# Query side of a fused attention and experts kernel: matrices' product ahead of the transposes, maxima in 64-row halves, and the last two steps of z on GpSimd

## The chip, the cores and the metric

The kernel runs on one NeuronCore of a Trainium2 chip. The metric is the device time of one execution in microseconds (us). Three runs of the kernel before gave 746.2, 748.6 and 752.27 us; their median is 748.6.

## The reference, cut to what matters

Two layers follow one another on `x` of 32 batches x 64 channels x 512 positions: attention, a quantised feed-forward, a second (linear) attention, and a mixture of experts. The change touches only the query half of the second attention:

```python
qh = jnp.einsum('bcn,oc->bon', q, Wq).reshape(b, HEADS, DIM_HEAD, -1)   # q: layer norm of x
qh = jax.nn.softmax(qh, axis=-2) * SCALE                                # over the 64 of one head
out = jnp.einsum('bhde,bhdn->bhen', context, qh)                        # context: from the key half
out = jnp.einsum('bcn,oc->bon', out.reshape(b, HIDDEN, -1), Wo) + bo[None, :, None]
norm = jnp.maximum(jnp.sqrt(jnp.sum(out * out, axis=1, keepdims=True)), 1e-12)
return out / norm * g * np.sqrt(DIM)                                    # added to x
```

The kernel has folded `context` and `Wo` of each batch into one matrix `M` ahead of this stage, so that one product of `M` with the normalised queries gives `out`.

## The kernel before, in words

`x` stays in SBUF as 16 tiles of 128 rows (two batches of 64 channels) by 512 positions. Stages follow one another, each a block with its own instruction list on every engine; the stage here is `query_side`, from about 443 to 681 us of the span. It walks through 64 **slots** g = 4t + c: tile t, quarter c of its positions (128 positions, for both batches). Every engine has its instructions written out in one loop over g, and works them off in that order; semaphores join them. What one slot's queries go through takes several slots:

- TensorE, `queries` (L1541): three pairs of f16 products, each with the two batches in the two 64-row halves of the array, into one of two PSUM buffers `psQ`.
- VectorE (L1378): the negated maximum of each head, 2 x 8 values for each position, into `mq` (two blocks of 32 columns, of which 8 are filled).
- TensorE, `shift` (L1548): `mq` transposed into `psR`; ScalarE (L1485) copies that to `mT`.
- TensorE, `fold` (L1554): one pair of products adds the maxima to `psQ`, `mT` against an indicator `ind`, with 32 rows of the array each.
- ScalarE, exponentials (L1472) from `psQ` to `eq`; VectorE sums them (L1384) and takes the reciprocals (L1387); GpSimd multiplies them in (L1453) into `qn`.
- TensorE, `turn` (L1563): eight f32 transposes of `qn` into the single buffer `psX`; ScalarE (L1479) copies that to `qT`. The turn stands two slots behind the fold.
- TensorE, `out` (L1573): for a whole tile, the product of `M` with `qT`, in two halves, one in the slot with c = 3 and one in the next slot with c = 0. ScalarE makes `y` and the squares (L1490, L1492); in the slot with c = 1 TensorE sums the squares over channels (L1595); ScalarE makes logarithm (c = 1) and inverse norm `inv` (L1502, c = 2).
- VectorE (L1392, c = 3): z = min(inv, 1e12) * y in one instruction. GpSimd (L1448, c = 3): x + z.

VectorE also makes the low half of the next tile's normalised x (L247) and the mean and variance of finished tiles (L1398); GpSimd makes the normalised x (L233) and its high half (L240).

ScalarE's order within a slot g is fixed: exponentials of g - 1, then the copy of the turn of g - 3, then the copy of the shift of g:

```python
if is_slot(g - 1):
    exponentials(g - 1)
if is_slot(g - 3):
    transposed(g - 3)
if is_slot(g):
    shift(g)
```

In the texts below "the fold of c = 2" is the one that adds the maxima of a slot with c = 2; TensorE issues it in the next slot, c = 3.

Of the kernel before, what the change touches and what calls it, by code (L numbers as in the profile page):

```python
# [26 lines left out]
P = 128  # L27
D = 64
# [37 lines left out]
def wait(eng, sem, value):  # L66

    if not isinstance(value, int) or value > 0:
        eng.wait_ge(sem, value)
# [1259 lines left out]
def query_side(nc, a, k):  # L1329

    with ExitStack() as ctx:
        s = Scope(nc, ctx, "query")
        gbo = s.sb("gbo", [P, 1])
        xs_hi, xs_lo, lo_ok = k.qs.xs_hi, k.qs.xs_lo, k.qs.lo_ok
        mq = [s.sb(f"mq{p}", [P, 2, 32], BF16) for p in range(2)]
        mT = [s.sb(f"mT{p}", [D, P], BF16) for p in range(2)]
        eq = [s.sb(f"eq{i}", [P, 2 * HEADS, D]) for i in range(3)]
        lq = s.sb("lq", [P, 2 * HEADS])
        rq = [s.sb(f"rq{p}", [P, 2 * HEADS]) for p in range(2)]
# [7 lines left out]
        six = s.sb("six", [P, 6])  # L1347
        psQ = [s.ps(f"psQ{i}", [P, 2, 512]) for i in range(2)]
        psX = s.ps("psX", [P, 2, 512])
        psR = s.ps("psR", [D, P], BF16)  # L1350
        psF = s.ps("psF", [P, 512])
        (init_ok, q_ps, mq_ok, r_ps, mT_ok, f_ps, eq_ok, lq_ok, rq_ok, qn_ok, x_ps, qT_ok, o_ps,
         y_ok, sq_ok, ss_ps, ln_ok, inv_ok, z_ok, x_ok, st_ok, mv_ok) = (s.sem(n) for n in (
             "init_ok q_ps mq_ok r_ps mT_ok f_ps eq_ok lq_ok rq_ok qn_ok x_ps qT_ok o_ps "
             "y_ok sq_ok ss_ps ln_ok inv_ok z_ok x_ok st_ok mv_ok").split())
        begin_x, act_x, end_x = row_rstd(k, 4, REAR, lambda e: None)
        block = s.block()
        begin_f, act_f, end_f = row_rstd(k, 5, FORE, lambda e: e.wait_ge(mv_ok, TILES // 2))
# [4 lines left out]
        def is_slot(g):  # L1363
            return 0 <= g < SLOTS

        def is_tile(t):
            return 0 <= t < TILES

        @block.vector
        def _(dve):  # L1370
            def low(t):
                wait(dve, q_ps, NC * (t - 1))
                query_low(dve, k, t)

            def queries_max(g):
                dve.wait_ge(q_ps, g + 1)
                wait(dve, r_ps, g - 1)
                dve.tensor_reduce(mq[g % 2][:, :, 0:HEADS], psQ[g % 2][:, :, :].rearrange("p b (h d) -> p b h d", d=D), X,  # L1378
                                  ALU.max, negate=True).then_inc(mq_ok, 1)

            def sums(g):
                dve.wait_ge(eq_ok, g + 1)
                wait(dve, rq_ok, g)
                dve.tensor_reduce(lq[:, :], eq[g % 3][:, :, :], X, ALU.add).then_inc(lq_ok, 1)  # L1384
                dve.wait_ge(lq_ok, g + 1)
                wait(dve, qn_ok, g - 1)
                dve.reciprocal(rq[g % 2][:, :], lq[:, :]).then_inc(rq_ok, 1)  # L1387

            def normalised(u):
                dve.wait_ge(inv_ok, u + 1)  # L1390
                wait(dve, x_ok, u)
                dve.scalar_tensor_tensor(out=z[:, :], in0=inv[:, :], scalar=1e12, in1=y[:, :], op0=ALU.min,  # L1392
                                         op1=ALU.mult).then_inc(z_ok, 1)

            def stats(u):
                dve.wait_ge(x_ok, u + 1)
                wait(dve, mv_ok, u)
                dve.bn_stats(six[:, :], k.x[:, u, :]).then_inc(st_ok, 1)  # L1398
                dve.wait_ge(st_ok, u + 1)
                dve.bn_aggr(k.mv[:, u, :], six[:, :]).then_inc(mv_ok, 1)  # L1400

            for p in range(2):
                dve.memset(mq[p][:, :, :], 0.0).then_inc(init_ok, 1)
            dve.tensor_tensor(gbo[:, :], k.g8[:, :], k.bo1[:, :], ALU.mult).then_inc(init_ok, 1)
            for m in range(2):
                dve.tensor_copy(k.AW[:, m, :, RANK:GATE], k.WT[:, m, :, 0:EXPERTS]).then_inc(init_ok, 1)
            dve.wait_ge(init_ok, 5)
            for g in range(LAST):
                t, c = g // NC, g % NC
                if is_slot(g):  # L1410
                    queries_max(g)
                if c == 1 and is_tile(t - 3):
                    stats(t - 3)
                if c == 2 and is_tile(t + 1):
                    low(t + 1)
                if c == 3 and is_tile(t - 2):
                    normalised(t - 2)
                if is_slot(g - 1):
                    sums(g - 1)
                if g == SLOTS:  # L1420
                    dve.wait_ge(k.rs.rstd_ok, 6)
                    tail_normed(dve, k, 0)
                    tail_normed(dve, k, 1)
                if 0 < g - SLOTS <= READY:
                    tail_low(dve, k, g - SLOTS - 1)
                if g == SLOTS + 1:
                    tail_normed(dve, k, 2)
            stats(TILES - 1)

        @block.gpsimd  # L1430
        def _(pool):
            def normed(t):
                query_normed(pool, k, t)

            def high(t):
                wait(pool, q_ps, NC * (t - 1))
                query_high(pool, k, t)

            for g in range(LAST):
                t, c = g // NC, g % NC  # L1440
                if c == 0 and is_tile(t + 1):
                    normed(t + 1)
                if c == 1 and is_tile(t + 1):
                    high(t + 1)
                if c == 3 and is_tile(t - 2):
                    u = t - 2
                    pool.wait_ge(z_ok, u + 1)
                    pool.tensor_tensor(k.x[:, u, :], k.x[:, u, :], z[:, :], ALU.add).then_inc(x_ok, 1)  # L1448
                if is_slot(g - 1):
                    m = g - 1  # L1450
                    pool.wait_ge(rq_ok, m + 1)
                    wait(pool, x_ps, m - 1)
                    pool.tensor_tensor(qn[m % 2][:, :, :], eq[m % 3][:, :, :],  # L1453
                                       rq[m % 2][:, :].unsqueeze(2).broadcast_to([P, 2 * HEADS, D]),
                                       ALU.mult).then_inc(qn_ok, 1)
                if g == REAR_SLOT:
                    pool.tensor_scalar(k.qs.nmean[:, REAR], k.mv[:, REAR, 0], -1.0, None, ALU.mult).then_inc(k.qs.nmean_ok, 1)
                    begin_x(pool)
                if g == REAR_SLOT + 2:
                    pool.wait_ge(k.qs.nmean_ok, 2)  # L1460
                    end_x(pool)
                if g == FORE_SLOT:
                    begin_f(pool)
                if g == FORE_SLOT + 2:
                    end_f(pool)
# [67 lines left out]
        def _(pe):  # L1533
# [16 lines left out]
            def fold(g):  # L1550
                pe.wait_ge(mT_ok, g + 1)
                for b in range(2):
                    rows = slice(32 * b, 32 * b + 32)
                    mm = pe.matmul(psQ[g % 2][:, b, :], mT[g % 2][rows, :], k.ind[rows, :], start=False, stop=True,  # L1554
                                   skip_group_check=True)
                mm.then_inc(f_ps, 1)

            def turn(g):
                pe.wait_ge(qn_ok, g + 1)
                wait(pe, qT_ok, g)  # L1560
                for b in range(2):
                    for j in range(NC):
                        mm = pe.transpose(psX[:, b, j * P:(j + 1) * P],  # L1563
                                          qn[g % 2][:, b * HEADS + 2 * j:b * HEADS + 2 * j + 2, :].rearrange("p h d -> p (h d)"),
                                          k.ident[:, :])
                mm.then_inc(x_ps, 1)
# [11 lines left out]
            for g in range(LAST):  # L1578
                t, c = g // NC, g % NC
                if is_slot(g):  # L1580
                    queries(g)
                if is_slot(g - 1):
                    fold(g - 1)
                if is_slot(g - 3):
                    turn(g - 3)
                if c == 3 and is_tile(t - 1):
                    out(t - 1, 0)
                    out(t - 1, 1)
                if c == 0 and is_tile(t - 2):
                    out(t - 2, 2)  # L1590
                    out(t - 2, 3)
                if c == 1 and is_tile(t - 2):
                    pe.wait_ge(sq_ok, t - 1)
                    pe.wait_ge(y_ok, t - 1)
                    pe.matmul(psF[:, :], k.blk[:, :], sq[:, :], start=True, stop=True).then_inc(ss_ps, 1)  # L1595
                if g < 3:
                    idle_products(pe, k, psF[:, :], 3)
                if is_slot(g):
                    shift(g)
                if g == SLOTS + 4:  # L1600
                    idle_products(pe, k, psQ[0][:, 0, :], 5)
# [463 lines left out]
```

## Time and profile before

| | |
|---|---|
| three runs, us | 746.2, 748.6, 752.27 |
| span of the profiled execution, us | 747.9 (its time as a run is not given apart; the median run is 0.7 above it) |
| PE busy | 690.3 us, 92% |
| DVE busy | 606.0 us, 81% |
| ACT busy | 489.8 us, 65% |
| POOL busy | 377.6 us, 50% |
| granted TensorE clock, mean | 0.989 |
| query stage, first query product to first tail product | 442.7 to 680.9 us |

PE is TensorE, PEld its loading of weights, DVE VectorE, ACT ScalarE, POOL GpSimd. In a timeline row stand the start, the time taken, engine, line, operation, output and inputs, and in brackets how long the engine sat idle before it and what ended that. Several records of one line in sequence are drawn together as one row (x2, x8). Records of matmuls overlap, because they are pipelined: from start to start is how long the engine is taken.

### The profile page before, as it was taken

To read this page: it belongs to the slowest core of one execution; us is meant where nothing else is said; L and a number is where in the kernel's file an instruction comes from. 1 tells how busy PE (TensorE), PEld (TensorE's weight loads), DVE (VectorE), ACT (ScalarE), POOL (GpSimd) and SP (SyncE) were. 2 spreads that over 40 slices of the span, in tenths; PEclk is the share of its full clock that TensorE was granted. 3 is DMA by queue.
4 is the path that set the end of the run, shared out by engine and by line. 5 is a ranking of instruction groups with operands and counts; after the bars stand their busy time and mean duration, and the time that the engine had idled before them with its cause. 6 is when DMAs were issued, how large, how long until landed. Compare 5 with 4: busy or idle time off the path is not lost. (4 is left out here: it accounts for less than half of the span.)

```text
span 747.9 us, 17919 instructions
## 1 busy us (share of the span) xinstructions
PE 690.3 (92%) x6736; PEld 353.2 (47%) x6736; DVE 606.0 (81%) x973; ACT 489.8 (65%) x885; POOL 377.6 (50%) x328
## 2 busy tenths in 40 slices
PE   6999999999977777799999988999999999987997
PEld 2454545554545555444444434444444444443643
DVE  7888788978745767669999859899999999986455
ACT  4878866676715666576776716787787887874440
POOL 2000009999943575441221317776776777752224
PEclk9999999999999999999999999999999999999999
DMA  6234546556335223014244220000000000015606
GB/s 172 82 126 163 197 158 169 132 150 174 80 82 122 71 76 82 10 35 80 54 79 72 55 39 1 1 2 1 1 2 1 1 2 1 1 30 85 113 1 226
DMA packets 92601, 54.73 MB, mean 73 GB/s; under 512 B 76964, under 2 KB 76964, under 8 KB 92516
## 3 DMA queue, kind: packets, MB, share of 16 engines
q1 hardware_dynamic: 91764, 53.06, 28.0%
q8 instruction: 55, 0.90, 0.5%
q10 hardware_dynamic: 752, 0.52, 0.3%
q14 instruction: 30, 0.25, 0.1%
HBM read 32.00 MB, written 4.19 MB: 48 GB/s over the span
## 5 line engine op out<-in xcount | busy, mean ns | idle before, releaser
L1453 POOL TENSOR_TENSOR query_qn<-query_eq,query_rq 128x1024 f32<-128x1024 f32 x64 | 121.9, 1904 | 52.4 <-DVE query_rq L1387 50.5
L695 ACT ACTIVATE keys_ek<-keys_psK,keys_mk 128x512 f32<-128x512 f32 x128 | 86.8, 683 | 37.5 <-DVE keys_mk L545 35.6
L545 DVE TENSOR_REDUCE keys_mk<-keys_psK 128x2 f32<-128x1024 f32 x64 | 77.9, 1218 | 16.2 <-PE keys_psK L754 15.9
L1378 DVE TENSOR_REDUCE query_mq<-query_psQ 128x16 bf16<-128x1024 f32 x64 | 75.4, 1177 | 4.3 <-PE query_psQ L1541 4.2
L1384 DVE TENSOR_REDUCE query_lq<-query_eq 128x16 f32<-128x1024 f32 x64 | 77.2, 1207 | 1.8 <-ACT query_eq L1472 1.7
L1472 ACT ACTIVATE query_eq<-query_psQ 128x1024 f32<-128x1024 f32 x64 | 65.1, 1017 | 19.0 <-PE query_psQ L1554 19.0
L1563 PE MATMUL query_psX<-all_ident,query_qn 128*128 128x128 f32 x512 | 70.8, 282 | 0.4 <-ACT query_qT L1479 0.4
L765 PE MATMUL keys_psT<-all_ident,keys_ek 128*128 128x128 f32 x512 | 70.8, 282 | 0.0
L777 PE MATMUL keys_psG<-keys_eT,keys_cT 128*64 128x512 f32 x256 | 69.0, 617 | 1.0 <-issue 0.9
L765 PEld LDWEIGHTS keys_psT<-all_ident,keys_ek 128*128 128x128 f32 x512 | 55.5, 142 | 28.2 <-issue 20.0
L1479 ACT ACTIVATE query_qT<-query_psX 128x1024 f32<-128x1024 f32 x64 | 65.4, 1022 | 1.1 <-PE query_psX L1563 1.1
L1199 POOL TENSOR_SCALAR ff_hr<-ff_h,ff_qs 128x1376 f32<-128x1376 f32 x16 | 22.6, 1413 | 80.5 <-DVE ff_qs L1245 77.6
L1563 PEld LDWEIGHTS query_psX<-all_ident,query_qn 128*128 128x128 f32 x512 | 55.6, 142 | 16.1 <-issue 15.2
L1573 PE MATMUL query_psF<-query_qT,all_M 128*64 128x512 f32 x256 | 61.8, 604 | 1.1 <-ACT query_qT L1479 1.1
L510 POOL TENSOR_SCALAR keys_st<-all_ring 128x1024 bf16<-128x1024 f32 (+2 forms) x16 | 60.7, 3795 | 1.3
L498 POOL TENSOR_SCALAR keys_cs_hi<-all_cf 128x512 f16<-128x512 f32 x16 | 10.0, 624 | 94.7 <-DMA all_cf<-in_ctx_dram 87.8
L550 DVE COPY keys_eT<-keys_psT 128x512 f32<-128x512 f32 x80 | 53.2, 681 | 3.0 <-PE keys_psT L765 3.0
L1272 ACT ACTIVATE ff_r<-ff_psG,all_sg 128x512 f32<-128x512 f32 (+1 forms) x48 | 30.8, 642 | 26.8 <-PE ff_psG L1300 25.2
L1300 PE MATMUL ff_psG<-all_wgT,all_ff_xT 128*128 128x512 bf16 (+1 forms) x192 | 45.0, 357 | 0.3 <-PEq L871 0.3
L1305 PE MATMUL ff_psU<-all_wuT,all_ff_xT 128*128 128x512 bf16 (+1 forms) x192 | 45.0, 357 | 0.0
L1314 PE MATMUL ff_psD<-all_wdT,ff_hT 128*128 128x512 bf16 (+1 forms) x176 | 40.7, 379 | 4.2 <-DMA ff_hT<-ff_hq 4.2
L1485 ACT ACTIVATE query_mT<-query_psR 64x128 bf16<-64x128 bf16 x64 | 17.1, 267 | 37.9 <-PE query_psR L1548 37.9
(283 smaller groups left out, 1473.9 us busy)
## 6 DMA issues: line engine op xcount, KB each, us to landing
all_ring<-in_L_ffn_w_down_dram SPq DMA_DIRECT2D x8, 688.0 KB, 4.7
all_ring<-in_L_ffn_w_gate_dram SPq DMA_DIRECT2D x10, 512.0 KB, 4.7
all_ring<-in_L_ffn_w_up_dram SPq DMA_DIRECT2D x10, 512.0 KB, 3.9
all_x_res<-in_x_dram SPq DMA_DIRECT2D x4, 1024.0 KB, 6.5
att_ctx_n<-in_ctx_dram SPq DMA_DIRECT2D x16, 256.0 KB, 3.2
out_dram<-all_x_res SPq DMA_DIRECT2D x16, 256.0 KB, 2.2
all_cf<-in_ctx_dram SPq DMA_DIRECT2D x15, 256.0 KB, 2.7
att_w_nat<-in_L_ffn_W_dram SPq DMA_DIRECT2D x4, 256.0 KB, 4.5
```

Source lines behind the costliest of these rows:

```text
L510: pool.tensor_scalar(st[v % 2][:, 0:w], r, -ROUND, 0.0, ALU.add, ALU.add).then_inc(cast_ok, 1)
L545: dve.tensor_reduce(mk[:, c, :], psK[c % 2][:, :, :], X, ALU.max, negate=True).then_inc(mk_ok, 1)
L695: act.activation(ek[t % 2][b][:, c, :], psK[c % 2][:, b, :], ACT.Exp, bias=mk[:, c, b:b + 1], accum_out=le[t % 2][:, b, c:c + 1]).then_inc ...
L765: mm = pe.transpose(chunk(psT[b], c), chunk(ek[t % 2][b][:, c, :], j), k.ident[:, :])
L777: mm = pe.matmul(psG[HALF[b], :], cT[t % 2][:, j, b * D:(b + 1) * D], eT[b][:, j, :], start=j == 0, stop=j == NC - 1)
L1378: dve.tensor_reduce(mq[g % 2][:, :, 0:HEADS], psQ[g % 2][:, :, :].rearrange("p b (h d) -> p b h d", d=D), X, ALU.max, negate=True).then_in ...
L1384: dve.tensor_reduce(lq[:, :], eq[g % 3][:, :, :], X, ALU.add).then_inc(lq_ok, 1)
L1453: pool.tensor_tensor(qn[m % 2][:, :, :], eq[m % 3][:, :, :], rq[m % 2][:, :].unsqueeze(2).broadcast_to([P, 2 * HEADS, D]), ALU.mult).then_ ...
L1472: act.activation(eq[g % 3][:, :, :].rearrange("p h d -> p (h d)"), psQ[g % 2][:, :, :].rearrange("p b n -> p (b n)"), ACT.Exp).then_inc(eq ...
L1479: act.activation(qT[t % 2][:, :, c * P:(c + 1) * P], psX[:, :, :].rearrange("p b (j n) -> p (b j) n", n=P), ACT.Copy).then_inc(qT_ok, 1)
L1563: mm = pe.transpose(psX[:, b, j * P:(j + 1) * P], qn[g % 2][:, b * HEADS + 2 * j:b * HEADS + 2 * j + 2, :].rearrange("p h d -> p (h d)"), ...
L1573: mm = pe.matmul(psF[HALF[b], :], k.M[:, 2 * t + b, j, :], qT[t % 2][:, b * NC + j, :], start=j == 0, stop=j == NC - 1)
```

## The change

`mq` becomes two blocks of 64 columns (8 filled, the rest zero), so that its transpose has 128 rows, and the fold takes 64 rows of the array for each batch, as the query products do. In the slots with c = 3 and c = 0 the halves of `out` are issued ahead of the turn. z is made on GpSimd in two steps, a clamp (L1441 of the changed kernel) and a product (L1443), ahead of the addition, and no longer on VectorE.

```diff
-        mq = [s.sb(f"mq{p}", [P, 2, 32], BF16) for p in range(2)]
-        mT = [s.sb(f"mT{p}", [D, P], BF16) for p in range(2)]
+        mq = [s.sb(f"mq{p}", [P, 2, D], BF16) for p in range(2)]
+        mT = [s.sb(f"mT{p}", [P, P], BF16) for p in range(2)]
...
-        psR = s.ps("psR", [D, P], BF16)
+        psR = s.ps("psR", [P, P], BF16)
...
-            def normalised(u):
-                dve.wait_ge(inv_ok, u + 1)
-                wait(dve, x_ok, u)
-                dve.scalar_tensor_tensor(out=z[:, :], in0=inv[:, :], scalar=1e12, in1=y[:, :], op0=ALU.min,
-                                         op1=ALU.mult).then_inc(z_ok, 1)
...
-                if c == 3 and is_tile(t - 2):
-                    normalised(t - 2)
...
                 if c == 3 and is_tile(t - 2):
                     u = t - 2
+                    pool.wait_ge(inv_ok, u + 1)
+                    wait(pool, x_ok, u)
+                    pool.tensor_scalar(z[:, :], inv[:, :], 1e12, None, ALU.min).then_inc(clamp_ok, 1)
+                    pool.wait_ge(clamp_ok, u + 1)
+                    pool.tensor_tensor(z[:, :], z[:, :], y[:, :], ALU.mult).then_inc(z_ok, 1)
                     pool.wait_ge(z_ok, u + 1)
                     pool.tensor_tensor(k.x[:, u, :], k.x[:, u, :], z[:, :], ALU.add).then_inc(x_ok, 1)
...
-                    rows = slice(32 * b, 32 * b + 32)
-                    mm = pe.matmul(psQ[g % 2][:, b, :], mT[g % 2][rows, :], k.ind[rows, :], start=False, stop=True,
+                    mm = pe.matmul(psQ[g % 2][:, b, :], mT[g % 2][HALF[b], :], k.ind[HALF[b], :], start=False, stop=True,
...
-                if is_slot(g - 3):
-                    turn(g - 3)
                 if c == 3 and is_tile(t - 1):
                     out(t - 1, 0)
                     out(t - 1, 1)
                 if c == 0 and is_tile(t - 2):
                     out(t - 2, 2)
                     out(t - 2, 3)
+                if is_slot(g - 3):
+                    turn(g - 3)
```

On TensorE, a slot with c = 3 and what follows stood like this before (fold L1554, turn L1563, out L1573, shift L1548, then the next queries and the next fold):

```order
L1554 MATMUL query_psQ<-all_ind,query_mT 128x512 x2
L1563 MATMUL query_psX<-all_ident,query_qn 128x128 x8
L1573 MATMUL query_psF<-query_qT,all_M 64x512 x4
L1548 MATMUL query_psR<-all_ident,query_mq 64x128
L1541 MATMUL query_psQ<-all_wq_hi,all_wk_hi 128x512 x2
L1541 MATMUL query_psQ<-all_wq_hi,all_wv_wo 128x512 x2
L1541 MATMUL query_psQ<-all_wq_lo,all_wk_hi 128x512 x2
L1554 MATMUL query_psQ<-all_ind,query_mT 128x512 x2
```

and now (fold L1550, out L1569, turn L1559, shift L1545, queries L1538):

```order
L1550 MATMUL query_psQ<-all_ind,query_mT 128x512 x2
L1569 MATMUL query_psF<-query_qT,all_M 64x512 x4
L1559 MATMUL query_psX<-all_ident,query_qn 128x128 x8
L1545 MATMUL query_psR<-all_ident,query_mq 128x128
L1538 MATMUL query_psQ<-all_wq_hi,all_wk_hi 128x512 x2
L1538 MATMUL query_psQ<-all_wq_hi,all_wv_wo 128x512 x2
L1538 MATMUL query_psQ<-all_wq_lo,all_wk_hi 128x512 x2
L1550 MATMUL query_psQ<-all_ind,query_mT 128x512 x2
```

The turn moved from ahead of `out` to behind it, next to the shift; the slots with c = 1 and c = 2 have the order they had.

On GpSimd, around the addition to x, before (L1453 is the product for `qn`, L1448 the addition):

```order
L1453 TENSOR_TENSOR query_qn<-query_eq,query_rq 128x1024 x2
L1448 TENSOR_TENSOR all_x_res<-all_x_res,query_z 128x512
L1453 TENSOR_TENSOR query_qn<-query_eq,query_rq 128x1024
L233 TENSOR_SCALAR all_wv_wo<-all_x_res,all_q_nmean,all_rstd 128x512
L1453 TENSOR_TENSOR query_qn<-query_eq,query_rq 128x1024
```

and now (L1441 clamp, L1443 product, L1445 addition, L1450 the product for `qn`):

```order
L1450 TENSOR_TENSOR query_qn<-query_eq,query_rq 128x1024 x2
L1441 TENSOR_SCALAR query_z<-query_inv 128x512
L1443 TENSOR_TENSOR query_z<-query_z,query_y 128x512
L1445 TENSOR_TENSOR all_x_res<-all_x_res,query_z 128x512
L1450 TENSOR_TENSOR query_qn<-query_eq,query_rq 128x1024
L233 TENSOR_SCALAR all_wv_wo<-all_x_res,all_q_nmean,all_rstd 128x512
L1450 TENSOR_TENSOR query_qn<-query_eq,query_rq 128x1024
```

Two instructions were put ahead of the addition, and with it ahead of the `qn` product that follows.

## Rows read from the trace of the kernel before

**Rows 1.** Windows, one stretch: us, then each engine's busy us, clock, DMA.

```profile
514.00:568.00 54.00, 52.91 (x335) 24.84 (x336) 53.34 (x63) 42.93 (x62) 39.56 (x28) 1.00 0.01 1
```

**Rows 2.** Timeline of TensorE: the folds of c = 2 of two tiles.

```profile
464.04 0.39 PE L1554 MATMUL query_psQ<-all_ind,query_mT 32*128 32x512 bf16 x2 [0.25 <-ACT query_mT L1485]
...
657.81 0.39 PE L1554 MATMUL query_psQ<-all_ind,query_mT 32*128 32x512 bf16 x2
```

**Rows 3.** Timeline, a slot with c = 3 and its next fold.

```profile
560.92 0.39 PE L1554 MATMUL query_psQ<-all_ind,query_mT 32*128 32x512 bf16 x2
...
562.26 1.94 PE L1573 MATMUL query_psF<-query_qT,all_M 128*64 128x512 f32 x8
562.37 1.03 ACT L1479 ACTIVATE query_qT<-query_psX 128x1024 f32<-128x1024 f32 x1
...
562.54 1.16 DVE L1378 TENSOR_REDUCE query_mq<-query_psQ 128x16 bf16<-128x1024 f32 x1
...
564.02 0.22 PE L1548 MATMUL query_psR<-all_ident,query_mq 128*64 128x128 bf16 x1
...
564.28 0.27 ACT L1485 ACTIVATE query_mT<-query_psR 64x128 bf16<-64x128 bf16 x1 [0.89 <-PE query_psR L1548]
564.40 0.38 PE L1541 MATMUL query_psQ<-all_wq_hi,all_wv_wo 64*128 64x512 f16 x2
...
564.62 0.38 PE L1541 MATMUL query_psQ<-all_wq_lo,all_wk_lo 64*128 64x512 f16 x2
...
564.93 0.39 PE L1554 MATMUL query_psQ<-all_ind,query_mT 32*128 32x512 bf16 x2
```

**Rows 4.** Timeline of the same tile, slots with c = 0, 1 and 2.

```profile
568.29 0.27 ACT L1485 ACTIVATE query_mT<-query_psR 64x128 bf16<-64x128 bf16 x1 [0.89 <-PE query_psR L1548]
...
568.95 0.39 PE L1554 MATMUL query_psQ<-all_ind,query_mT 32*128 32x512 bf16 x2
...
571.50 0.27 ACT L1485 ACTIVATE query_mT<-query_psR 64x128 bf16<-64x128 bf16 x1
...
572.08 0.39 PE L1554 MATMUL query_psQ<-all_ind,query_mT 32*128 32x512 bf16 x2
...
572.39 1.09 PE L1563 MATMUL query_psX<-all_ident,query_qn 128*128 128x128 f32 x8
...
573.52 1.02 ACT L1479 ACTIVATE query_qT<-query_psX 128x1024 f32<-128x1024 f32 x1
...
573.64 0.24 PE L1548 MATMUL query_psR<-all_ident,query_mq 128*64 128x128 bf16 x1 [0.15 <-DVE query_mq L1378]
...
574.44 0.26 ACT L1485 ACTIVATE query_mT<-query_psR 64x128 bf16<-64x128 bf16 x1
...
574.76 0.39 PE L1554 MATMUL query_psQ<-all_ind,query_mT 32*128 32x512 bf16 x2
```

**Rows 5.** Timeline of the same tile: GpSimd and VectorE around z.

```profile
562.70 1.90 POOL L1453 TENSOR_TENSOR query_qn<-query_eq,query_rq 128x1024 f32<-128x1024 f32 x1 [2.05 <-DVE query_rq L1387]
...
563.62 1.53 DVE L1392 SCALAR_TENSOR_TENSOR query_z<-query_inv,query_y 128x512 f32<-128x512 f32 x1
...
565.23 1.27 POOL L1448 TENSOR_TENSOR all_x_res<-all_x_res,query_z 128x512 f32<-128x512 f32 x1 [0.63 <-DVE query_z L1392]
...
566.65 1.90 POOL L1453 TENSOR_TENSOR query_qn<-query_eq,query_rq 128x1024 f32<-128x1024 f32 x1
...
569.26 1.09 PE L1563 MATMUL query_psX<-all_ident,query_qn 128*128 128x128 f32 x8
```

**Rows 6.** One line's view: duration min/median/max in ns, first and last start.

```profile
L1448 POOL TENSOR_TENSOR all_x_res<-all_x_res,query_z x16: 1262/1272/1654, 481.9 to 678.4; 128x512 f32<-128x512 f32 x16
```

**Rows 7.** Timeline of the stage's end, and an operation of one input on GpSimd.

```profile
571.14 0.62 POOL L240 TENSOR_SCALAR all_wk_hi<-all_wv_wo 128x512 f16<-128x512 f32 x1
...
664.83 0.78 ACT L1490 ACTIVATE query_y<-query_psF,query_gbo,all_g 128x512 f32<-128x512 f32 x1 [0.85 <-PE query_psF L1573]
...
677.60 0.69 DVE L1392 SCALAR_TENSOR_TENSOR query_z<-query_inv,query_y 128x512 f32<-128x512 f32 x1 [3.70 <-ACT query_inv L1502]
```

More of the change, by code:

```diff
@@ L1349, in query_side @@
         psX = s.ps("psX", [P, 2, 512])
-        psR = s.ps("psR", [D, P], BF16)
+        psR = s.ps("psR", [P, P], BF16)
         psF = s.ps("psF", [P, 512])
         (init_ok, q_ps, mq_ok, r_ps, mT_ok, f_ps, eq_ok, lq_ok, rq_ok, qn_ok, x_ps, qT_ok, o_ps,
-         y_ok, sq_ok, ss_ps, ln_ok, inv_ok, z_ok, x_ok, st_ok, mv_ok) = (s.sem(n) for n in (
+         y_ok, sq_ok, ss_ps, ln_ok, inv_ok, clamp_ok, z_ok, x_ok, st_ok, mv_ok) = (s.sem(n) for n in (
              "init_ok q_ps mq_ok r_ps mT_ok f_ps eq_ok lq_ok rq_ok qn_ok x_ps qT_ok o_ps "
-             "y_ok sq_ok ss_ps ln_ok inv_ok z_ok x_ok st_ok mv_ok").split())
+             "y_ok sq_ok ss_ps ln_ok inv_ok clamp_ok z_ok x_ok st_ok mv_ok").split())
         begin_x, act_x, end_x = row_rstd(k, 4, REAR, lambda e: None)
```

## The prediction, as it was put on record

> **What bounds the kernel now.** I went first to the windows over the query stage, then to its timeline, tile by tile. In the windows VectorE looks like the bound: of 54 us it is busy 53.34, TensorE 52.91 [rows 1]. By that view alone, taking z off VectorE would be worth its whole time. So I asked the timeline what the pace hangs on, and took the fold (the product that adds the maxima) as the clock, since it comes once a slot and everything behind it waits for it. From the fold of c = 2 in one tile to that 14 tiles later it is 193.77 us, 13.84 a tile [rows 2]. Within a tile the folds follow at 4.01, 4.02, 3.13 and 2.68 us [rows 3, 4].
>
> Each of the four steps is closed by TensorE and ScalarE alone. In the slot with c = 3 TensorE goes from fold to turn to `out` to shift to queries to the next fold: `out` at 562.26, shift at 564.02, queries, fold at 564.93, with no wait. VectorE had the maxima for that shift ready at 563.70 (562.54 + 1.16), 0.32 ahead of it [rows 3]. c = 0 is the same. In c = 2 no `out` stands between turn and shift, and there the step is closed by ScalarE: turn at 572.39, copy of the turn at 573.52 for 1.02, copy of the shift at 574.44 right behind it, fold at 574.76 [rows 4]. The shift of that slot waits for VectorE's maxima, 0.15, and starts at 573.64 [rows 4]; ScalarE takes its result up 0.8 later, so that wait is hidden. VectorE is nearly full, but follows.
>
> What the reader should see above all: **the `out` that stands behind the turn covers ScalarE's copy of the turn.** In c = 3 that copy runs from 562.37 to 563.40 beside `out`, ScalarE is then idle for 0.89 and takes up the shift the moment it is there, at 564.28 [rows 3]. ScalarE's order is copy of the turn, then copy of the shift, and the diff does not touch it.
>
> **The change, part by part.**
>
> *The order of `out` and turn.* In c = 3 and c = 0 the turn now ends where the shift begins, as it does in c = 2 today. The step from fold to fold becomes: 0.31 from fold to the next product (572.08 to 572.39), 1.76 for `out` (562.26 to 564.02), and 2.37 from the start of a turn that nothing covers to the next fold (572.39 to 574.76) [rows 3, 4]. That is 4.44 instead of 4.01, so **+0.43**. `out` stands in 15 slots with c = 3 and 14 with c = 0 that a fold follows: 29 x 0.43 = **12.5 us**. `out` itself waits for nothing new: the last copy of its `qT` precedes, on ScalarE, the copy of the shift that the fold ahead of it has waited for.
>
> Bounds of this term: TensorE changes the shape of its array tiles twice there (128*64 to 128*128 and so on). The row that shows such a change is the one from the last query pair to the fold: 0.31, where a pair follows a pair after 0.22 (564.40, 564.62, 564.93 [rows 3]), so 0.09 a change; one more for each of 29 slots gives 15. Below, the handshake from turn over ScalarE may be 0.1 shorter where ScalarE has been idle; that gives 9.6. I take 12.5, because the c = 2 slot shows the very sequence.
>
> *The step of c = 0 to c = 1.* ScalarE goes without a gap from the copy of one shift, 568.29, to the end of the next, 571.77 [rows 4], because `y` and the squares lie between. Today the fold stands 0.39 after the first of these copies ends; in the changed order it stands right behind it (0.05). Then the next fold can't come before 3.48 - 0.27 = 3.21 us instead of 3.13: +0.08 in 14 tiles, **1.1 us**. Bounds 0 and 2.
>
> *The 64-row fold.* 64 query-to-fold changes of shape go, 0.09 each. They would be worth 5.8 us on a TensorE that runs through; in three of four slots the fold now waits for ScalarE, and in the fourth too by the paragraph above. I cost it at nothing; the cover is ScalarE's copy, and if that were not what ends last, 5.8 us would come back. The copy of the shift has twice the partitions and as many columns; I cost it at the 0.27 it has.
>
> *z.* VectorE loses 1.43 to 1.53 us a tile. It only follows, so that gives nothing. Part of that time was a wait: z takes 1.53 where GpSimd's product for `qn` runs beside it, to 0.55 after its end (562.70 + 1.90 = 564.60; z ends 565.15 [rows 5]), and 0.69 where GpSimd is idle [rows 7]. The Trainium skill, GPSIMD Engine Reference, Key points, says that the two engines share an SBUF interface and contend in instructions with two SBUF inputs; the rows agree, and by that rule the relief of VectorE is real, but not more than those 1.53 us.
>
> GpSimd gains a clamp and a product a tile. The nearest rows: 0.62 for an operation of one input [rows 7], 1.27 for one of two [rows 5]. They come out of idle time: GpSimd sat 0.63 before the addition [rows 5]. Its chain from the `qn` product that ends at 564.60 is then clamp, product, addition, `qn` product, 0.62 + 1.27 + 1.27 + 1.90 and some 0.25 of handshakes, so that this `qn` is ready at 569.9 where it was 568.55 (566.65 + 1.90). Its turn stands at 569.26 today [rows 5]; in the new order two longer steps lie ahead, so 569.26 + 0.86 = 570.1. It still fits, by 0.2. Costed at nothing.
>
> *The end.* After the last fold the copy of turn and `y` change places: `y` waited 0.85 for `out` [rows 7], and now waits for a copy of a turn that comes behind `out`; I take **+0.9** (bounds 0 and 1.2). The last tile's z is in nobody's shadow: clamp 0.62, product 1.27 and a handshake instead of 0.69 [rows 7]: **+1.2** (bounds 0.6 and 1.7).
>
> **Sum:** 12.5 + 1.1 + 0.9 + 1.2 = 15.7 us on a span of 747.9, 763.6; the median of the runs stands 0.7 above that span, so **764.3** for the median.
>
> **The rivals.**
>
> *A. VectorE is the bound after all (faster).* For it: 53.34 of 54 us [rows 1]. Against it: the slack of 0.32 at the shift [rows 3], and a c = 2 step in which its lateness is hidden. If folds followed the maxima, each tile would lose z's 1.45 us and TensorE would have to find as much: 15 tiles, 22 us, 727. It decides from the point where the shift starts at the end of the maxima in c = 3 and c = 0 and ScalarE is idle before it. Chance 0.04.
>
> *B. The changes of shape decide (faster).* Before, there are four a slot (query to fold, fold to turn, then into and out of the 128*64 form of `out` and shift), 16 a tile. With the fold in the queries' form and the shift in the turn's, 2 remain in c = 1 and c = 2 and 3 in c = 3 and c = 0: 10. Six at 0.09 [rows 3], 14.5 tiles: -8 us, 741. The Trainium skill, TensorEngine Tiling (Array Packing), Key Properties, has the rule that a change of tiling mode drains TensorE. By it the new order is the better one, if TensorE never waits; the rows show that it would wait for ScalarE. Chance 0.05.
>
> *C. GpSimd becomes late (slower still).* The slack of 0.2 is gone if its added operations take what its slowest addition took, 1.65 for 1.27 [rows 6]: two of these and a clamp of 0.77 are 0.9 more, 0.7 beyond the slack, 14 times: +9 to 10, 774. Chance 0.06.
>
> *D. No difference.* The copy of the turn is hidden in another way, or A and B give back what the order costs: 746 to 754. Chance 0.08.
>
> **How the numbers follow.** My forecast has 0.77; its own range is 757 to 771, from the bounds above (758.8 to 768.6) and 2 us of scatter of the runs. Half of C belongs inside, and the upper end of D. Range 753 to 773, which leaves out A, B, most of D and half of C. About 1% (7.5 us) is what can be told from no change. Faster by over 1%: A and B, 0.09. Within 1%: D, 0.08. Slower: 0.83.
>
> **What would show it.** In the changed profile the folds should follow at about 4.44, 4.44, 3.21 and 2.68, 14.8 us a tile. ScalarE's copy of the shift should start at the end of its copy of the turn in c = 3, 0 and 2, and its idle time before the shift's copy, 0.89 twice a tile, should move to before the copy of the turn. VectorE should show idle time before the maxima. The clamp should take about 0.62 and the product 1.27, and the turn should not wait for GpSimd. I am wrong if the folds of c = 3 and c = 0 still follow at 4.0 or less, if TensorE's waits for VectorE were what set the pace, or if a turn waits for `qn`.

## The result, and the profile after

The changed kernel takes **776.1 us** (median of four runs, 774.3 to 778.4), the kernel before 749.6 beside it: ratio 1.037, 95% interval 1.0342 to 1.0399. The direction was forecast, the size was not: 764.3 was predicted, 773 was the upper end. The profiled execution took 778.4, 2.2 above the median. Ratios are of undisturbed executions alone: one of the twelve of `rows64_vector_order` below had a mean granted TensorE clock of 0.654 and took 970 us, and stands in that kernel's median only.

The head of the page after, and the window that answers to [rows 1]:

```profile
span 776.2 us, 17908 instructions
...
PE 690.7 (89%) x6709; PEld 353.0 (45%) x6736; DVE 592.5 (76%) x957; ACT 489.0 (63%) x885; POOL 420.5 (54%) x360
```

```profile
514.00:568.00 54.00, 47.39 (x304) 21.87 (x302) 44.04 (x53) 38.17 (x57) 46.63 (x34) 1.00 0.00 1
```

TensorE is as busy in sum as before, in a longer span. In the window VectorE has lost 9 of its 53.3 us and TensorE 5.5 of its 52.9: no engine is full any more. Only GpSimd has gained, 7 us.

One tile of the stage after, timeline of TensorE, ScalarE and GpSimd; folds, `out`, turns, the copies and GpSimd's chain, other rows left out (answers to [rows 3 to 5]):

```profile
556.81 0.39 PE L1550 MATMUL query_psQ<-all_ind,query_mT 64*128 64x512 bf16 x2 [0.21 <-ACT query_mT L1482]
557.13 1.94 PE L1569 MATMUL query_psF<-query_qT,all_M 128*64 128x512 f32 x8
558.71 1.90 POOL L1450 TENSOR_TENSOR query_qn<-query_eq,query_rq 128x1024 f32<-128x1024 f32 x1 [2.04 <-DVE query_rq L1387]
559.00 1.09 PE L1559 MATMUL query_psX<-all_ident,query_qn 128*128 128x128 f32 x8
560.13 1.02 ACT L1476 ACTIVATE query_qT<-query_psX 128x1024 f32<-128x1024 f32 x1 [1.84 <-PE query_psX L1559]
560.70 1.49 POOL L1441 TENSOR_SCALAR query_z<-query_inv 128x512 f32<-128x512 f32 x1
561.05 0.27 ACT L1482 ACTIVATE query_mT<-query_psR 128x128 bf16<-128x128 bf16 x1
561.37 0.39 PE L1550 MATMUL query_psQ<-all_ind,query_mT 64*128 64x512 bf16 x2 [0.47 <-ACT query_mT L1482]
562.27 1.27 POOL L1443 TENSOR_TENSOR query_z<-query_z,query_y 128x512 f32<-128x512 f32 x1
563.62 1.27 POOL L1445 TENSOR_TENSOR all_x_res<-all_x_res,query_z 128x512 f32<-128x512 f32 x1
564.85 1.90 POOL L1450 TENSOR_TENSOR query_qn<-query_eq,query_rq 128x1024 f32<-128x1024 f32 x1
565.94 0.39 PE L1550 MATMUL query_psQ<-all_ind,query_mT 64*128 64x512 bf16 x2 [0.47 <-ACT query_mT L1482]
566.80 1.09 PE L1559 MATMUL query_psX<-all_ident,query_qn 128*128 128x128 f32 x8 [0.48 <-POOL query_qn L1450]
569.40 0.38 PE L1550 MATMUL query_psQ<-all_ind,query_mT 64*128 64x512 bf16 x2
572.09 0.39 PE L1550 MATMUL query_psQ<-all_ind,query_mT 64*128 64x512 bf16 x2 [0.21 <-ACT query_mT L1482]
```

Folds follow at 4.56, 4.57, 3.46 and 2.69 us: 15.28 a tile instead of 13.84. Two things are to be seen. **First**, `out` (557.13) stands ahead of the turn (559.00). ScalarE sits idle 1.84 until that turn, copies it for 1.02, and takes up the copy of the shift only at 561.05; TensorE waits 0.47 for it. **Second**, GpSimd works without a gap from 558.71 to 566.75, its clamp takes 1.49, and the turn at 566.80 waits 0.48 for the `qn` at the end of that chain.

The waits after (total us, how many, the longest) show both places:

```profile
ACT query_qT L1476 <- PE query_psX L1559: 56.2, 32, 1.9
...
PE query_psX L1559 <- POOL query_qn L1450: 6.4, 12, 1.3
```

The 28.3 us by which the span grew divide by the folds of the two traces. From the first fold to the last it was 215.7 us and is 237.7: **+22.0**. From the last fold to the end it was 86.4 and is 90.05: **+3.65**. The other 2.7 lie ahead of the first fold, where nothing was changed: it stands at 445.83 before, at 448.49 here, and at 442.6 to 445.9 in the traces of the experiments, whatever their change; I put that down to scatter between executions. The two traces also differ by the granted clock: each has one short stretch at half of it, the one before in the first slots (1.1 us, see `vector_order_alone`), the one after in tile 13 (1.6 us, last section).

### The profile page after: what moved, and what is told of

The parts are those of the page before. It is cut to its first block and busy times, and to the rows that moved or that the text cites. A ratio compares the mean times of both kernels' runs of the same rounds, so it can differ in the third digit from the quotient of the medians.

```text
span 776.2 us, 17908 instructions
## 1 busy us (share of the span) xinstructions
PE 690.7 (89%) x6709; PEld 353.0 (45%) x6736; DVE 592.5 (76%) x957; ACT 489.0 (63%) x885; POOL 420.5 (54%) x360
## 5 line engine op out<-in xcount | busy, mean ns | idle before, releaser
L1450 POOL TENSOR_TENSOR query_qn<-query_eq,query_rq 128x1024 f32<-128x1024 f32 x64 | 121.9, 1906 | 41.1 <-DVE query_rq L1387 41.0
L1559 PE MATMUL query_psX<-all_ident,query_qn 128*128 128x128 f32 x512 | 70.0, 280 | 8.0 <-POOL query_qn L1450 6.4
L1559 PEld LDWEIGHTS query_psX<-all_ident,query_qn 128*128 128x128 f32 x512 | 54.9, 141 | 44.1 <-issue 27.0
L1569 PE MATMUL query_psF<-query_qT,all_M 128*64 128x512 f32 x256 | 61.8, 604 | 1.1 <-ACT query_qT L1476 1.1
L1272 ACT ACTIVATE ff_r<-ff_psG,all_sg 128x512 f32<-128x512 f32 (+1 forms) x48 | 30.9, 643 | 26.6 <-PE ff_psG L1300 25.0
L723 ACT ACTIVATE keys_eT<-keys_psT 128x512 f32<-128x512 f32 x48 | 28.7, 598 | 19.2 <-PE keys_psT L765 18.9
```

Of the source, the lines that this page charges most:

```text
L1450: pool.tensor_tensor(qn[m % 2][:, :, :], eq[m % 3][:, :, :], rq[m % 2][:, :].unsqueeze(2).broadcast_to([P, 2 * HEADS, D]), ALU.mult).then_ ...
L1559: mm = pe.transpose(psX[:, b, j * P:(j + 1) * P], qn[g % 2][:, b * HEADS + 2 * j:b * HEADS + 2 * j + 2, :].rearrange("p h d -> p (h d)"), ...
L1569: mm = pe.matmul(psF[HALF[b], :], k.M[:, 2 * t + b, j, :], qT[t % 2][:, b * NC + j, :], start=j == 0, stop=j == NC - 1)
```

## The experiments

The theories, as the expectations letter them: U holds that ScalarE's uncovered copy of the turn sets the new pace; V that VectorE holds the kernel with the 64-row fold; A to D are the prediction's rivals. Ratios are to the kernel before, on the same chip, with 95% intervals. "Steps" are the four times from fold to fold of a steady tile, in the order c = 2 to 3, 3 to 0, 0 to 1, 1 to 2; before they are 4.01, 4.02, 3.13, 2.68, sum 13.84 [rows 2 to 4].

### order_alone

The kernel before with `out` ahead of the turn, and nothing else:

```diff
-                if is_slot(g - 3):
-                    turn(g - 3)
                 if c == 3 and is_tile(t - 1):
...
                     out(t - 2, 3)
+                if is_slot(g - 3):
+                    turn(g - 3)
```

> Only the order of the matrices' product and the turn is changed; the fold keeps 32 rows and z stays on VectorE. Theory U (the copy of the turn on ScalarE loses its cover in c = 3 and c = 0): folds at about 4.55, 4.55, 3.2 and 2.7 us, 15.0 a tile, 16 to 19 us over the kernel before (1.022 to 1.025), and ScalarE waits about 1.85 us for the turn twice a tile. Rival G (the loss is GpSimd's alone, the order is harmless): folds stay at 4.0, 4.0, 3.1, 2.7, under 0.5% slower.

Measured: 764.5 us, ratio 1.021 (1.0186 to 1.0235). Steps 4.55, 4.55, 3.23, 2.68: 15.01. ScalarE and TensorE in a slot with c = 3, timeline:

```profile
560.49 1.02 ACT L1479 ACTIVATE query_qT<-query_psX 128x1024 f32<-128x1024 f32 x1 [1.86 <-PE query_psX L1563]
...
561.41 0.26 ACT L1485 ACTIVATE query_mT<-query_psR 64x128 bf16<-64x128 bf16 x1
...
561.72 0.39 PE L1554 MATMUL query_psQ<-all_ind,query_mT 32*128 32x512 bf16 x2 [0.34 <-ACT query_mT L1485]
```

The 0.89 of idle time that ScalarE had ahead of the shift's copy [rows 3] has moved ahead of the turn's copy and grown, and the fold follows the two copies. The mechanism of the order term stands; its size is 0.54 for 0.43.

### z_alone

The kernel before with z on GpSimd:

```diff
-                if c == 3 and is_tile(t - 2):
-                    normalised(t - 2)
...
+                    pool.tensor_scalar(z[:, :], inv[:, :], 1e12, None, ALU.min).then_inc(clamp_ok, 1)
+                    pool.wait_ge(clamp_ok, u + 1)
+                    pool.tensor_tensor(z[:, :], z[:, :], y[:, :], ALU.mult).then_inc(z_ok, 1)
```

> Only z is moved to GpSimd in two steps; order and 32-row fold as before. Theory U with the late qn: the clamp takes 1.49 us, qn of c = 2 is ready about 1.4 us after TensorE wants to turn it, so the step from c = 0 to c = 1 grows from 3.13 to about 4.5 and the others stay; about 15.2 us a tile, 18 to 23 us slower (1.025 to 1.03). Rival U' (only the order costs, GpSimd has room): the same folds as before, within 0.5%, plus 2 us at the end of the stage.

Measured: 772.0 us, ratio 1.0319 (1.0291 to 1.0347). Steps 4.01, 4.02, 4.58, 2.68: 15.29. GpSimd's clamp, its `qn`, and the turn that waits for it:

```profile
556.74 1.49 POOL L1441 TENSOR_SCALAR query_z<-query_inv 128x512 f32<-128x512 f32 x1
...
560.89 1.90 POOL L1450 TENSOR_TENSOR query_qn<-query_eq,query_rq 128x1024 f32<-128x1024 f32 x1
...
562.85 1.09 PE L1560 MATMUL query_psX<-all_ident,query_qn 128*128 128x128 f32 x8 [1.39 <-POOL query_qn L1450]
```

One step of four has grown, by 1.45, the one in which the turn takes the `qn` behind z. Alone, this part costs 24.1 us and the order 16.6, 40.8 together, yet the whole change costs 26.6: they don't add. The next runs show why.

### rows64_alone

The kernel before with the maxima folded in the queries' form:

```diff
-        mq = [s.sb(f"mq{p}", [P, 2, 32], BF16) for p in range(2)]
+        mq = [s.sb(f"mq{p}", [P, 2, D], BF16) for p in range(2)]
...
-                    mm = pe.matmul(psQ[g % 2][:, b, :], mT[g % 2][rows, :], k.ind[rows, :], start=False, stop=True,
+                    mm = pe.matmul(psQ[g % 2][:, b, :], mT[g % 2][HALF[b], :], k.ind[HALF[b], :], start=False, stop=True,
```

> Only the fold is made of 64 rows. If TensorE's changes of shape were on the path: 0.09 less in three steps of a tile, folds at 3.92, 3.92, 3.04, 2.68, some 4 us faster (0.995). Theory U, with VectorE nearly full: the gain is eaten in c = 2, where the shift then waits longer for VectorE's maxima, so 13.7 to 13.84 a tile and within 0.3% of the kernel before.

Measured: 747.3 us, ratio 0.9989 (0.9967 to 1.0012): no difference. Steps 4.03, 4.02, 3.02, 2.70: 13.77. Only the step of c = 0 to c = 1 gains, 0.11. In c = 3 the last query pair is now followed by the fold after 0.21 (562.94 to 563.15) instead of 0.31, and `out` by the shift after 1.87 (560.46 to 562.33) instead of 1.76: one change of shape goes and another comes.

### clamp_two_ops

The changed kernel, whose clamp is followed by a multiplication by 1 in the same instruction:

```diff
-pool.tensor_scalar(z[:, :], inv[:, :], 1e12, None, ALU.min)
+pool.tensor_scalar(z[:, :], inv[:, :], 1e12, 1.0, ALU.min, ALU.mult)
```

> The changed kernel, with the clamp written with a second operation (times 1.0) in the same instruction; the value is the same. If the form with one operation is what costs 1.49 us: the clamp takes 0.61 to 0.7, the turn no longer waits for qn in c = 1, folds at 4.56, 4.56, 3.25, 2.69, and 4 to 6 us less than the changed kernel (1.030 to 1.033 of the kernel before). If f32 output or the value min costs it: 1.49 again and the same time as the changed kernel (1.037).

Measured: 782.2 us, ratio 1.044 (1.0416 to 1.0464). I had thought that an instruction of two operations takes the 0.62 of L240; it takes longer than one of a single operation. GpSimd by lines (mean ns behind the sum):

```profile
L1441 POOL TENSOR_SCALAR query_z<-query_inv 128x512 f32<-128x512 f32 x16 | 30.8, 1922 | 7.9 <-ACT query_inv L1499 6.7
```

The miss is of use as a dose: the clamp took 0.435 more, and the tile 0.43 more (15.71), all of it in the step of c = 0 to c = 1 (3.90).

### clamp_min_max

The changed kernel with another second operation, which leaves the values as they are since `inv` is positive:

```diff
-pool.tensor_scalar(z[:, :], inv[:, :], 1e12, None, ALU.min)
+pool.tensor_scalar(z[:, :], inv[:, :], 1e12, 0.0, ALU.min, ALU.max)
```

> The changed kernel, with the clamp written as min with 1e12 and then max with 0 in one instruction; inv is never negative, so the value is the same. Theory F (GpSimd's time for one input hangs on the pair of operations; min with max took 0.61 in the kernel before): the clamp takes 0.61 to 0.65, the turn stops waiting for qn in c = 1, the step from c = 0 to c = 1 falls from 3.47 to 3.23 to 3.3, 15.05 to 15.1 a tile; 5 to 8 us less than the changed kernel (1.026 to 1.030 of the kernel before). Rival (anything but multiply-add is slow from f32 to f32 here): 1.5 to 1.9 and 1.037 to 1.044.

Measured: 769.4 us, ratio 1.03 (1.0262 to 1.0338).

```profile
L1441 POOL TENSOR_SCALAR query_z<-query_inv 128x512 f32<-128x512 f32 x16 | 9.8, 614 | 8.8 <-ACT query_inv L1499 7.8
```

With the clamp at the 0.61 that I had priced, the steps are 4.57, 4.56, 3.24, 2.70: 15.07, those of the order alone to 0.06, and no turn of a steady tile waits for `qn`. So the prediction's sentence on GpSimd, "It still fits", holds at its own price, and falls at the true one.

### z_rows64_minmax

The changed kernel with the cheap clamp and the turn put back ahead of `out`.

```diff
+                if is_slot(g - 3):
+                    turn(g - 3)
                 if c == 3 and is_tile(t - 1):
...
-                if is_slot(g - 3):
-                    turn(g - 3)
```

> The changed kernel without the change of order, with the clamp as min and max: 64-row fold and z on GpSimd at its cheapest. Theory (qn late by clamp, product and handshakes, less the 0.63 that GpSimd sat idle): the turn of c = 2 is late by some 0.6, step c = 0 to c = 1 at 3.6 to 3.8, the others 3.92 to 4.02 and 2.68; 14.1 to 14.4 a tile and 4 to 9 us slower than the kernel before (1.006 to 1.012). Rival (VectorE was what held the 64-row kernel at 13.77, and its relief now pays): 13.5 a tile and 4 us faster (0.995).

Measured: 758.9 us, ratio 1.0146 (1.0114 to 1.0177). Steps 4.03, 4.02, 3.68, 2.68: 14.42. Without the order change even the cheap clamp makes GpSimd late:

```profile
PE query_psX L1559 <- POOL query_qn L1450: 10.3, 15, 0.9
```

**Four kernels now give one rule for the pace.** Tile time less clamp is 15.28 - 1.49 = 13.79 in the changed kernel, 15.29 - 1.49 = 13.80 in z alone, 15.71 - 1.92 = 13.79 with two operations and 14.42 - 0.615 = 13.81 here. With z on GpSimd the loop through GpSimd closes at 13.80 plus the clamp, whichever order TensorE has. The order's own loop closes at 15.0 to 15.07. The longer of the two decides: with the 0.61 clamp the order does (15.07 against 14.41), with the 1.49 clamp GpSimd (15.29 against 15.07). That is why the two costs don't add: the shorter loop is hidden in the longer. The rule is read from steady tiles, and the 13.80 is a remainder of four traces, not followed instruction by instruction. The tiles ahead of the first z pay for the order alone: 14.53 and 15.06 in the changed kernel.

### order_copy_last

`order_alone` with ScalarE copying the shift ahead of the turn in the slots with c = 3 and c = 0:

```diff
+                if is_slot(g) and c in (0, 3):
+                    shift(g)
                 if is_slot(g - 3):
                     transposed(g - 3)
-                if is_slot(g):
+                if is_slot(g) and c not in (0, 3):
                     shift(g)
```

> The order alone, and ScalarE takes the copy of the shift ahead of the copy of the turn in the slots with c = 3 and c = 0. Theory U (the fold waits for a copy of the turn that nothing covers): those two steps fall from 4.55 to 4.0 to 4.1; the copies then lie in the next step, where ScalarE was full already (y and squares), so c = 0 to c = 1 grows from 3.23 to 3.9 to 4.3; together 14.7 to 15.0 a tile, 0 to 5 us less than the order alone. Rival (the longer step is TensorE's own, changes of shape around the product): 4.5 stays in both steps.

Measured: 762.3 us, ratio 1.0194 (1.0159 to 1.023); steps 4.14, 4.14, 3.81, 2.68: 14.77.

```profile
567.12 0.27 ACT L1485 ACTIVATE query_mT<-query_psR 64x128 bf16<-64x128 bf16 x1 [2.02 <-PE query_psR L1550]
567.29 1.00 ACT L1479 ACTIVATE query_qT<-query_psX 128x1024 f32<-128x1024 f32 x1
...
567.77 0.39 PE L1556 MATMUL query_psQ<-all_ind,query_mT 32*128 32x512 bf16 x2
```

With the copies swapped, the fold no longer waits, and 0.41 of the 0.54 goes from each of the two steps; what is left, 0.12, is about the change of shape between `out` and turn. So the uncovered copy is shown as the cause, by the steps; by the whole time this kernel and `order_alone` can't be told apart. Little is won: of those 0.82 a tile, 0.58 come back in the step of c = 0 to c = 1. ScalarE closes that step: it works without a gap from 556.49 to 560.88, the turn waits 0.28 for its late copy (557.81), and the product that sums the squares starts at 558.96, when ScalarE has just ended the squares (558.91).

### rows64_vector_order

The 64-row fold, and on VectorE the low half and z issued between a slot's sums and its reciprocals, a time at which GpSimd waits for those reciprocals:

```diff
+                between(g + 1)
                 dve.wait_ge(lq_ok, g + 1)
...
+            def between(g):
+                t, c = g // NC, g % NC
+                if c == 2 and is_tile(t + 1):
+                    low(t + 1)
+                if c == 3 and is_tile(t - 2):
+                    normalised(t - 2)
...
-                if c == 2 and is_tile(t + 1):
-                    low(t + 1)
-                if c == 3 and is_tile(t - 2):
-                    normalised(t - 2)
                 if is_slot(g - 1):
                     sums(g - 1)
+                else:
+                    between(g)
```

> The 64-row fold, z on VectorE, TensorE's order as before; on VectorE the low half of x and z are issued between a slot's sums and its reciprocals, where GpSimd has ended its product for qn and waits for these reciprocals, instead of ahead of the sums. Theory V (the 64-row kernel is held at 13.77 by VectorE, of which 0.85 twice a tile is waiting beside GpSimd): low and z take 0.7 instead of 1.53, the steps come to 3.92, 3.92, 3.03, 2.68, 13.55 a tile; 3 to 5 us faster than the kernel before (0.993 to 0.996). Rival (the two engines don't get in each other's way, or something else holds the 64-row kernel): 13.77 and no difference, or slower by the later reciprocals.

Measured: 745.9 us, ratio 0.9962 (0.9939 to 0.9985). Its steps and lines are read from the next run.

### rows64_vector_order_2

The same kernel.

> The 64-row fold with low half and z on VectorE between a slot's sums and its reciprocals, run again for an undisturbed profile. Theory V: low and z take 0.68, folds at 3.92, 3.92, 3.03, 2.68 to 2.70, 13.55 to 13.6 a tile, 0.993 to 0.997 of the kernel before. Rival: the gain of the first run came from elsewhere, and the folds stand at 13.77.

Measured: **744.4 us** (743.3 to 748.2) against 749.5, ratio 0.9943 (0.992 to 0.9965): half a per cent faster than the kernel before. Steps 4.03, 4.02, 3.02, 2.70: 13.77, as in the 64-row fold alone; from first to last fold 212.6 us for 215.7, of which 1.1 is the clock in the trace before (next run). VectorE's z by lines, and the window:

```profile
L1393 DVE SCALAR_TENSOR_TENSOR query_z<-query_inv,query_y 128x512 f32<-128x512 f32 x16 | 10.9, 682 | 4.7 <-ACT query_inv L1508 4.7
```

```profile
514.00:568.00 54.00, 52.55 (x338) 24.84 (x336) 46.90 (x64) 43.16 (x63) 39.82 (x28) 1.00 0.00 1
```

z takes 0.68 where it took 1.53 [rows 5]; VectorE has 7 us to spare in 54, and the steady tile is not shorter. V, which had VectorE hold the 64-row kernel at 13.77, falls.

### vector_order_alone

VectorE's new order in the kernel before, without the 64-row fold.

> The order on VectorE alone, with the 32-row fold and everything else as before. Theory V with the pace on TensorE and ScalarE in the kernel before: low and z take 0.68, VectorE gets some 1.7 us of idle time a tile, and the folds stay at 4.01, 4.02, 3.13, 2.68; within 0.3% of the kernel before (0 to 1 us less at the end). Rival A of the prediction (VectorE is the bound of the kernel before): folds shorter by as much, 13.0 a tile or less, 1% faster or more.

Measured: 746.0 us, ratio 0.9956 (0.9938 to 0.9975); steps 4.01, 4.02, 3.13, 2.68, those of before. The window; then folds near the start of the stage and the shift between two of them, here and before; last, the step from 454.84 before as a window (granted clock third from the end):

```profile
514.00:568.00 54.00, 52.90 (x337) 24.86 (x335) 46.97 (x63) 42.71 (x62) 40.57 (x28) 1.00 0.00 1
```

```profile
450.06 0.39 PE L1560 MATMUL query_psQ<-all_ind,query_mT 32*128 32x512 bf16 x2
...
452.09 0.24 PE L1554 MATMUL query_psR<-all_ident,query_mq 128*64 128x128 bf16 x1 [0.62 <-DVE query_mq L1378]
...
453.02 0.39 PE L1560 MATMUL query_psQ<-all_ind,query_mT 32*128 32x512 bf16 x2
...
455.70 0.39 PE L1560 MATMUL query_psQ<-all_ind,query_mT 32*128 32x512 bf16 x2
```

```profile
450.89 0.39 PE L1554 MATMUL query_psQ<-all_ind,query_mT 32*128 32x512 bf16 x2
...
453.91 0.24 PE L1548 MATMUL query_psR<-all_ident,query_mq 128*64 128x128 bf16 x1 [1.61 <-DVE query_mq L1378]
...
454.84 0.39 PE L1554 MATMUL query_psQ<-all_ind,query_mT 32*128 32x512 bf16 x2
...
458.66 0.39 PE L1554 MATMUL query_psQ<-all_ind,query_mT 32*128 32x512 bf16 x2
```

```profile
455.00:458.70 3.70, 3.70 (x19) 2.03 (x17) 2.79 (x4) 2.20 (x3) 3.36 (x3) 0.54 0.00 0
```

The cleanest test of rival A: 6.4 us less of VectorE in the window, TensorE's 52.9 unchanged, no step moved. VectorE's 99% was not the bound of the steady tiles. It was late in the first slots, ahead of any `out`: there the shift waited 1.61 for the maxima behind a low half of 1.54, and waits 0.62 behind one of 0.68, and the step is 2.96 for 3.95. The next step, 2.68 for 3.82, is another matter. Before, the granted clock was 0.54 in it; `order_alone`, `z_alone` and `rows64_alone`, whose VectorE keeps its order, have the same 3.95 and then 2.68 or 2.69, at a clock of 1.00. So of the 2.1 us between first and last fold (213.5 for 215.7), 1.0 is shown to be VectorE's order, and 1.1 is the clock in one trace. The medians differ by 3.5; the rest I did not place.

## Why the prediction was right in direction and wrong in size

| term, us | predicted | by the trace after |
|---|---|---|
| order, 29 steps | 12.5 | 15.9 (29 x 0.55) |
| steps c = 0 to c = 1 | 1.1 | 6.6 (order 1.4, GpSimd 3.6, clock in tile 13 1.6) |
| 64-row fold | 0 | 0 |
| z off VectorE | 0 | 0 |
| first slots | 0 | -1.2 (1.1 of it the clock before) |
| end | 2.1 | 3.65 |
| rest of the stage | 0 | 0.7 |
| ahead of the stage | 0 | 2.7 (scatter) |
| sum on the span | 15.7 | 28.3 |

**The order term: mechanism right, size short.** It was put together as 0.31 + 1.76 + 2.37. After, the parts are 0.32 (556.81 to 557.13), 1.87 (to 559.00) and 2.37 (to 561.37). The 1.76 was the time from `out` to the *shift*, which had the same 128*64 form; `out` is now followed by a turn in 128*128, and that costs 0.11 more. The prediction had this as its upper bound, one more change at 0.09 for each of 29 slots, and did not take it; that the c = 2 slot "shows the very sequence" was not so for this piece. The Trainium skill, TensorEngine Tiling (Array Packing), Key Properties, has a change of mode drain TensorE; the trace agrees, with the 0.11.

**GpSimd: the step that failed.** It is the sentence "It still fits, by 0.2. Costed at nothing." The clamp was priced at 0.62, from an instruction of L240 that multiplies, adds and writes f16. It takes 1.49. The chain from the end of one `qn` to the end of the next was forecast as 5.3; it is 6.14 (560.61 to 566.75), and the 0.84 between them is the clamp's 0.87. So the turn comes 0.48 late, a sign of being wrong that the prediction had named, and the steady tile takes 15.28 for the 15.07 of `clamp_min_max`. With the clamp at the price forecast, that kernel's 769.4 us lies inside the range. Rival C, lateness of GpSimd, happened on top of the order term, for a reason of its own: the additions kept their 1.27, the clamp was another instruction than I took it for. The nearer row stood in the trace of before: one operation, f32 to f32, the same size, by the line's view:

```profile
L340 POOL TENSOR_SCALAR att_w_nat<-att_w_nat x4: 1487/1498/1521, 241.1 to 273.6; 128x512 f32<-128x512 f32 x4
```

Of the step's 6.6 us, 1.4 is the order (3.23 for 3.13 in 14 tiles, near the 1.1 forecast), 1.6 a lower clock in tile 13 (last section), and the remaining 3.6 GpSimd. In tile 13 this step takes 5.89, 2.4 above the usual 3.47: 0.8 is the turn's longer wait for `qn` (1.28 for 0.48), the rest the clock. Ahead of that wait GpSimd has four small instructions for the next stage's row statistics (630.70 to 631.76), in a stretch from 619.87 to 634.34 without a wait; I take them for the cause, as z alone, two operations and `z_rows64_minmax` have longer steps in the same place and `clamp_min_max` has none. Before, they stand at 612.6 to 613.7 and the steps keep their 3.13.

**The 64-row fold** is worth nothing, as forecast, and for a reason near the one given. With the order change the steps are the same with it and without it (15.07, 15.01). In the old order it gains 0.11 in one step only: in c = 3 and c = 0 it saves the change from query to fold and gets one between `out` and shift instead (`rows64_alone`).

**z off VectorE** was rightly costed at nothing: `vector_order_alone` takes 6.4 us off VectorE in the window and moves no step. The shorter first slots after are not its doing. They lie ahead of the first z (the first addition is at 481.9 [rows 6]), and `order_alone`, whose z stays on VectorE, has them too.

**The end.** The 0.9 for the turn's copy ahead of `y` is there: from the last fold to the last tile's `out` 9.35 us instead of 8.44. The last z was put at +1.2 and is +2.2 (from the end of `inv` to the statistics of x, 4.30 for 2.10), again the clamp; 0.5 of the 3.65 I did not place:

```profile
703.38 1.49 POOL L1441 TENSOR_SCALAR query_z<-query_inv 128x512 f32<-128x512 f32 x1 [3.05 <-ACT query_inv L1499]
...
707.59 0.69 DVE L1392 BATCH_NORM_STATS2 query_six<-all_x_res 128x6 f32<-128x512 f32 x1 [6.32 <-POOL all_x_res L1445]
```

**The range.** It took in half of C, with the clamp never above 0.77. With the clamp at its nearest row, 1.5, the prediction's own working has `qn` at 570.8 and the turn at 570.1: the slack of 0.2 becomes a lateness of 0.7, and C's 774 the forecast. The 0.7 from span to run was short as well: in the result and the experiments a run stands 1.8 to 2.2 above its span.

## What to carry to other kernels

Price a moved instruction by the row with the same operations and types, not by one of the same engine and size. Before a product or a copy is moved in one engine's order, ask what it covers on the engine that reads its neighbour; and where two changes each lengthen a loop of their own, the longer loop sets the pace and the costs don't add. An engine at 99% in a window may still only follow: look for a step that closes without it, and test by giving it less to do.

## What the runs showed of the hardware

- **GpSimd's tensor-scalar time hangs on the pair of operations.** For 128x512, f32 to f32: `min` alone 1.49, `mult` alone 1.50 (L340), `min` and `mult` 1.92, `min` and `max` 0.61; `mult` and `add` into f16 0.62 [rows 7]. Two operations can be faster than one.
- **Two-input instructions of VectorE beside GpSimd.** z takes 1.53 beside `qn` [rows 5] and 0.68 where GpSimd waits, by moving it a few instructions. The Trainium skill, GPSIMD Engine Reference, Key points, has the two engines share their SBUF interfaces; the trace agrees, with these two numbers.
- **The granted clock fell for a few us, behind a wait of TensorE, in some traces.** In the changed kernel it did behind a wait of 1.28 us for a `qn` of tile 13 (644.48). Windows ahead of and behind it (granted clock in the third place from the end):

```profile
643.00:645.00 2.00, 0.72 (x7) 0.52 (x6) 1.44 (x4) 1.92 (x3) 2.00 (x2) 1.00 0.00 0
...
646.50:648.00 1.50, 1.50 (x7) 0.28 (x7) 0.00 (x0) 0.71 (x3) 1.42 (x3) 0.50 0.00 0
```

0.50 is 1.2 GHz of 2.4. From that turn to the next fold it is 4.22 us (644.48 to 648.70) where a steady tile takes 2.60 (566.80 to 569.40). The kernel with the cheap clamp has no such wait in that tile and keeps its 3.24 there. A wait alone does not bring the clock down: the changed kernel waits 1.73 at 456.56, and z alone 1.23 to 1.72 in each of thirteen tiles, at a clock of 1.00; before, a wait of 1.61 was followed by 0.54, and in `order_alone` the same wait by 1.00. What decides is not shown.
